# Exact input sums of a GRU kernel kept in SBUF instead of PSUM, a new order of VectorE's first items, and the router's condition products moved

**Trace summary.** The page is one execution under the profiler, slowest core; times in us unless marked ns, Lnnn a source line. Parts: engine busy times, 40 slices in busy tenths (PEclk is TensorE's granted clock), DMA queues, the critical chain, the costliest instruction groups (busy, mean ns, idle before and its releaser), DMA issues.

```text
span 74.9 us, 1874 instructions; the slowest of 8 cores (73.7 to 74.9 us)
## 1 busy us (share of the span) xinstructions
PE 68.3 (91%) x560; PEld 57.6 (77%) x560; DVE 57.8 (77%) x236; ACT 54.3 (72%) x225; POOL 9.5 (13%) x20
## 2 busy tenths in 40 slices
PE   5969699999999988999999999999899999999930
PEld 5955376578788748999999999999669888667800
DVE  0025989999999998998888899999962699988320
ACT  0728589999999999999999999999613594340000
POOL 6329302000000000000000000000006960000000
PEclk9999999999999999999999999999999999999998
DMA  0664930000000000000000000000000000000022
GB/s 0 166 205 70 343 129 9 4 4 0 0 0 0 9 0 0 0 0 4 0 0 9 4 0 0 0 0 0 9 0 4 0 0 0 0 0 0 0 77 72
DMA packets 1198, 2.10 MB, mean 28 GB/s; under 512 B 268, under 2 KB 1060, under 8 KB 1188
## 3 DMA queue, kind: packets, MB, share of 16 engines
q1 hardware_dynamic: 900, 1.74, 7.5%
q10 hardware_dynamic: 288, 0.24, 1.0%
HBM read 1.71 MB, written 0.26 MB: 26 GB/s over the span
## 4 chain that ended last, share of the span: by engine, by line
PE 59%; DVE 20%; issue 8%; DMA 6%; ACT 3%; DVEq 0%; ACTq 0%
PE bank L300 38%; PE bank L451 9%; DVE state_round L714 6%; DVE reset_round L706 6%; DMA w_in_sb<-w_in 6%; DVE update L710 6%; PE bank L508 5%; PE bank L502 3%; PE bank L495 1%; PE bank L467 1%; DVE x L719 1%; PE bank L361 1%; ACT cand L588 1%; DVE out_sb L824 1%; ACT cand L600 1%
## 5 line engine op out<-in xcount | busy, mean ns | idle before, releaser
L300 PE MATMUL bank<-state_full,w_rec_sb 128*128 128x128 f32 x112 | 18.9, 292 | 0.3 <-DVE state_full L714 0.2
L710 DVE SCALAR_TENSOR_TENSOR update<-z_gate,cand 128x128 f32<-128x128 f32 x60 | 16.9, 281 | 1.3 <-ACT cand L588 0.9
L600 ACT ACTIVATE cand<-bank 128x128 f32<-128x128 f32 x56 | 16.4, 294 | 1.1 <-PE bank L300 1.1
L597 ACT ACTIVATE z_gate<-bank 128x128 f32<-128x128 f32 x56 | 16.3, 291 | 0.0
L300 PEld LDWEIGHTS bank<-state_full,w_rec_sb 128*128 128x128 f32 x112 | 14.7, 190 | 1.1 <-ACT bank L610 0.3
L610 ACT ACTIVATE bank<-bank,bias_sum 128x256 f32<-128x256 f32 x28 | 12.7, 454 | 0.0
L714 DVE TENSOR_TENSOR_SCAN state_round<-z_gate,update 128x129 f16<-128x129 f32 x28 | 11.9, 424 | 0.1
L300 PE MATMUL bank<-state_round,w_rec_round 128*128 128x128 f16 x56 | 11.7, 220 | 0.3
L300 PE MATMUL bank<-reset_full,w_rec_sb 128*128 128x128 f32 x56 | 11.6, 288 | 0.4 <-ACT cand L600 0.4
L714 DVE TENSOR_TENSOR_SCAN state_full<-z_gate,update 128x129 f32<-128x129 f32 x28 | 11.7, 419 | 0.0
L300 PE MATMUL bank<-x_round,w_in_round 128*128 128x256 f16 x42 | 11.0, 280 | 0.6 <-ACT w_in_round L580 0.6
(11 more groups left out here) (95 smaller groups left out, 99.6 us busy)
## 6 DMA issues: line engine op xcount, KB each, us to landing
moe_w<-w_moe SPq DMA_DIRECT2D x1, 968.0 KB
x_sb<-x_t SPq DMA_DIRECT2D x2, 128.0 KB, 4.1
out_t<-out_sb SPq DMA_DIRECT2D x2, 128.0 KB, 2.9
w_in_sb<-w_in ACTq DMA_DIRECT2D x1, 195.0 KB, 4.2
w_rec_sb<-w_rec SPq DMA_DIRECT2D x1, 192.0 KB, 4.2
small_sb<-small ACTq DMA_DIRECT2D x1, 34.5 KB, 4.4
sel_sb<-selectors SPq DMA_DIRECT2D x1, 24.0 KB
```

Of the source, the lines that this page charges most:

```text
L300: return pe.matmul(dst, lhs, rhs, start=start, stop=stop, skip_group_check=True)
L597: return act.activation(z_gate[:, b:b + count, 1:SLOT], by_row(bank_of(Z, b, count)), ACT.Sigmoid)
L600: return act.activation(row_tokens(cand, b, count), bank_of(H, b, count), ACT.Tanh)
L710: return dve.scalar_tensor_tensor(out=update[:, b:b + count, 1:SLOT], in0=z_gate[:, b:b + count, 1:SLOT], scalar=1.0, in1=by_row(row_token ...
```

**Timings so far.**

| what | value |
|---|---|
| time, median of 3 runs | 76.75 us (76.47 to 77.0) |
| the profiled execution, its own time | 76.73 us |
| its span, slowest core | 74.9 us |
| spans of the 8 cores | 73.7 to 74.9 us |
| busy share of PE, DVE, ACT, POOL | 91%, 77%, 72%, 13% |
| busy in 20 to 22 us (float16 sweeps): PE, DVE, ACT | 2.00, 2.00, 1.95 us |
| busy in 38 to 42 us (float32 sweeps): PE, DVE, ACT | 4.00, 3.66, 4.00 us |
| granted TensorE clock in all stretches from 8 to 62 us | 1.00 |
| chain that ended last, by engine | PE 59%, DVE 20%, issue 8%, DMA 6%, ACT 3% |

**Reference program.**

```python
# x: (32, 128, 128) = batch, time, channel; one GRU over the rows, started from the state 'cond'
def step(H, xs):
    xz, xr, xh = xs                      # x @ Wx* + bx*, for all times at once
    Z = sigmoid(xz + H @ Whz.T + bhz)
    R = sigmoid(xr + H @ Whr.T + bhr)
    H_tilda = tanh(xh + R * H @ Whh.T + bhh)
    H_new = Z * H + (1.0 - Z) * H_tilda
    return H_new, H_new @ Whq.T + bhq
...
x = x + gru(x, cond)
# then a mixture of experts: one shared expert (silu, hidden 256), 8 routed experts
# (gelu, hidden 64 each), the top 2 by a router whose score is
s = sigmoid(x_flat @ router_w.T + t_emb @ router_t_w.T)
...
x = x + (shared_out + routed_out) / 3
```

**Patch.**

1. VectorE's first sweep: the updates of two rows stand together ahead of their scans, and the two first resets come earlier.
2. The exact input of R, Z and the candidate, with the bias, is written once to a new SBUF tile `in_full` by 12 ScalarE activations of a whole row (128 columns) in the float16 sweeps. Before, ScalarE wrote 4 rows of `in_high` and 4 of `in_low`, at other items.
3. GpSimd makes `in_high` and `in_low` from `in_full` with 4 instructions of 256 columns. The two TensorE products with the negated identity and that identity are gone.
4. The refills of R and Z in the float32 sweeps read `in_full` in SBUF with Copy and no bias operand. Before, they read PSUM with Identity and a bias operand.
5. The exact input products stand at other items.
6. The two router condition products of the first turn stand ahead of the last candidate product. Before, they came after it.

```diff
-KEEP_HIGH = {B + CB + b: b for b in range(B)}
-KEEP_REST = {2 * B + CB * c: c for c in range(CHUNKS)}
-KEEP_LOW = {item + B: b for item, b in KEEP_HIGH.items()}
-KEEP_EXACT = {3 * B + CB * (gate * B + b): (gate, b) for gate in (R, Z) for b in range(B)}
+EXACT_CAND = {B + 2 * c: c for c in range(CHUNKS)}
+KEEP_CAND = {B + 3 + 2 * b: b for b in range(B)}
+EXACT_GATE = {2 * B + 2 * (gate * B + b): (gate, b) for gate in (R, Z) for b in range(B)}
+KEEP_GATE = {4 * B - 1 + 2 * (gate * B + b): (gate, b) for gate in (R, Z) for b in range(B)}
...
+        in_full = sb("in_full", [P, GATES, N])
...
-        kept = {R: banks[6], Z: banks[7]}
-        in_ps = {gate: [kept[gate][:, c * CN:(c + 1) * CN] for c in range(CHUNKS)] for gate in kept}
-        cand_in = [banks[6], banks[7]]
+        exact_in = {R: banks[7], Z: banks[6], H: banks[6]}
...
             def exact_cand_input(c):
-                pe.matmul(cand_in[c][:, 0:CN], gate_cols(w_in_sb, H), tokens(x_sb, c), start=True, stop=True).then_inc(cand_in_done, 1)
-
-            def subtract_high(c):
-
-                pe.wait_ge(cand_high, (c + 1) * CB)
-                if c == 0:
-                    pe.wait_ge(ident_rounded, 2)
-                add(cand_in[c][:, 0:CN], ident_minus[:, :], tokens(in_high, c)).then_inc(cand_rest, 1)
+                pe.matmul(tokens(exact_in[H], c), gate_cols(w_in_sb, H), tokens(x_sb, c), start=True, stop=True).then_inc(exact_cand_done, 1)
...
-                if b == 0:
-                    pe.wait_ge(cand_low, CB if gate == R else B)
-                pe.matmul(row_tokens(kept[gate], b), gate_cols(w_in_sb, gate), row_tokens(x_sb, b), start=True, stop=True).then_inc(kept_done, 1)
+                if gate == Z and b == 0:
+                    pe.wait_ge(cand_kept, B)
+                pe.matmul(row_tokens(exact_in[gate], b), gate_cols(w_in_sb, gate), row_tokens(x_sb, b), start=True, stop=True).then_inc(exact_gate_done, 1)
...
+                if item in EXACT_GATE:
+                    exact_gate_input(*EXACT_GATE[item])
+                if item == ITEMS:
+                    pe.wait_ge(moe_loaded, 32)
+                    pe.wait_ge(cond_ready, 1)
+                    for c in range(CHUNKS):
+                        router_condition(c)
                 if item > B:
                     cand_of_item(item - 1)
...
-                if item == B:
-                    exact_cand_input(0)
                 if item == B + 1:
                     first_biases(1)
-                if item == B + 2:
-                    exact_cand_input(1)
-                if item in KEEP_REST:
-                    subtract_high(KEEP_REST[item])
-                if item in KEEP_EXACT:
-                    exact_gate_input(*KEEP_EXACT[item])
+                if item in EXACT_CAND:
+                    exact_cand_input(EXACT_CAND[item])
...
-                        act.wait_ge(kept_done, (gate + 1) * B)
+                        act.wait_ge(gate_kept, gate * B + (chunk_of(item) + 1) * CB)
                     c = chunk_of(item)
-                    act.activation(gate_bank[gate][c], in_ps[gate][c], ACT.Identity, bias=bias_of(gate)).then_inc(r_seeded if gate == R else z_seeded, 1)
-
-            def keep_cand(b, dst, low):
-
-                if low:
-                    act.wait_ge(cand_rest, b // CB + 1)
-                else:
-                    act.wait_ge(cand_in_done, b // CB + 1)
-                act.activation(row_tokens(dst, b), row_tokens(cand_in[b // CB], b % CB), ACT.Identity, bias=bias_of(H)).then_inc(cand_low if low else cand_high, 1)
+                    act.activation(gate_bank[gate][c], tokens(in_full[:, gate, :], c), ACT.Copy).then_inc(r_seeded if gate == R else z_seeded, 1)
+
+            def keep_row(gate, b):
+                return act.activation(row_tokens(in_full[:, gate, :], b), row_tokens(exact_in[gate], b), ACT.Identity, bias=bias_of(gate))
+
+            def keep_cand(b):
+
+                act.wait_ge(exact_cand_done, CHUNKS)
+                keep_row(H, b).then_inc(cand_kept, 1)
+
+            def keep_gate(gate, b):
+
+                act.wait_ge(exact_gate_done, (gate + 1) * B)
+                keep_row(gate, b).then_inc(gate_kept, 1)
...
-                    if item in KEEP_HIGH:
-                        keep_cand(KEEP_HIGH[item], in_high, False)
-                    if item in KEEP_LOW:
-                        keep_cand(KEEP_LOW[item], in_low, True)
+                    if item in KEEP_CAND:
+                        keep_cand(KEEP_CAND[item])
+                    if item in KEEP_GATE:
+                        keep_gate(*KEEP_GATE[item])
...
             weigh_of(0)
+            weigh_of(1)
             scan_of(0)
-            weigh_of(1)
             scan_of(1)
             weigh_of(2)
+            weigh_of(3)
+            reset_of_item(B)
             scan_of(2)
-            reset_of_item(B)
-            weigh_of(3)
+            reset_of_item(B + 1)
             scan_of(3)
-            reset_of_item(B + 1)
...
-            pool.tensor_scalar(ident_minus[:, :], ident_bf[:, :], -1.0, None, ALU.mult).then_inc(ident_rounded, 1)
...
+            for c in range(CHUNKS):
+                pool.wait_ge(cand_kept, (c + 1) * CB)
+                pool.tensor_copy(tokens(in_high, c), tokens(in_full[:, H, :], c)).then_inc(cand_high, 1)
+                pool.wait_ge(cand_high, c + 1)
+                pool.tensor_tensor(tokens(in_low, c), tokens(in_full[:, H, :], c), tokens(in_high, c).bitcast(F32), ALU.subtract).then_inc(cand_low, 1)
```

More of the change, by code:

```diff
@@ L102, in gru_moe_program @@
         ident_round = sb("ident_round", [P, P], F32R)
-        ident_minus = sb("ident_minus", [P, P], F32R)
         ident_bf = sb("ident_bf", [P, P], BF16)
@@ L181, in gru_moe_program @@
         ones_filled, ident_made, diagonal_ready, w_rec_r_rounded, w_rec_z_rounded, w_rec_h_rounded, ident_rounded = sem("ones_filled"), sem("ident_made"), sem("diagonal_ready"), sem("w_rec_r_rounded"), sem("w_rec_z_rounded"), sem("w_rec_h_rounded"), sem("ident_rounded")
-        first_done, cand_in_done, cand_high, cand_rest, cand_low, kept_done = sem("first_done"), sem("cand_in_done"), sem("cand_high"), sem("cand_rest"), sem("cand_low"), sem("kept_done")
+        first_done, exact_cand_done, cand_kept, cand_high, cand_low = sem("first_done"), sem("exact_cand_done"), sem("cand_kept"), sem("cand_high"), sem("cand_low")
+        exact_gate_done, gate_kept = sem("exact_gate_done"), sem("gate_kept")
         r_seeded, z_seeded = sem("r_seeded"), sem("z_seeded")
@@ L388, in seed_cand @@
                 if full:
-                    pe.wait_ge(cand_low, (chunk_of(item) + 1) * CB)
+                    pe.wait_ge(ident_rounded, 1)
+                    pe.wait_ge(cand_low, chunk_of(item) + 1)
                     seed_exact_cand(chunk_of(item))
@@ L415, in cand_of_item, with router_condition @@
                 recur(H, item % B, by_row(row_tokens(reset_of(item), item % B)), is_full(item)).then_inc(h_pre, 1)
+            def router_condition(c):
+                add(score_ps[c], ones[:, :], cond_router[:, c * CB:(c + 1) * CB, :], start=True)
             pe.wait_ge(diagonal_ready, R + 1)
@@ L456, in read_out @@
                 add(by_row(out_ps[c]), weights(W_Q), rows(state_end, c, 1, SLOT), stop=True).then_inc(y_done, 1)
-            def router_condition(c):
-                add(score_ps[c], ones[:, :], cond_router[:, c * CB:(c + 1) * CB, :], start=True)
             def router(turn, c):
@@ L518, in experts @@
             def experts(turn):
-                router_condition(0)
-                router_condition(1)
+                if turn == 1:
+                    for c in range(CHUNKS):
+                        router_condition(c)
                 read_out(turn, 0)
@@ L545, in experts @@
                 out_routed(turn, 1)
-            pe.wait_ge(moe_loaded, 32)
-            pe.wait_ge(cond_ready, 1)
             experts(0)
```

**Outcome.** The kernel now needs 0.8% less time.

The kernel took 76.11 us after the change, against 76.64 us before (medians of 20 runs each). The ratio is 0.992, with a 95% interval of 0.9899 to 0.9942. So it is faster by 0.4 to 0.8 us, where 2.4 us were forecast, and it lies above the range of 73.4 to 75.6 us. The profiled execution took 76.08 us, with spans of 72.9 to 74.2 us by core.

What follows compares the result with a forecast made beforehand. The prediction took ScalarE's refills, feeding a nearly full TensorE, to pace the float32 sweeps and VectorE the float16 sweeps. Gains of 1.7 + 0.4 + 0.4 - 0.1 = 2.4 us gave 74.3 us, between 73.4 and 75.6 us.

Steps and rivals of the forecast that it cites:

- GpSimd's four instructions cost little, as VectorE sets the pace there: Float16 sweeps: GpSimd's four instructions and four more ScalarE rows were together put at a cost of 0.1 us.
- ScalarE's added rows: Float16 sweeps: four more ScalarE rows, said to cost little, within 0.1 us shared with GpSimd's four instructions.
- The float32 sweeps: Refills without bias operand: 0.08 us back each, 0.16 per period; TensorE follows by 0.13, 1.7 us over about 13 periods.
- both refills of a period were counted: Float32 sweeps: two refills per period were said to lie in the loop that sets the pace, 0.16 us together.
- its way to a slower kernel: Float32 refills: reading SBUF lengthens each by 0.08 us, 26 add 2.1 us, giving 78.1 us; slower by over 1%: 0.03.
- The start: VectorE's first items: another update fills the 0.33 us wait, first resets come earlier; float16 sweeps keep about 0.4 us.
- The end: End of the sweeps: condition products moved into an idle stretch free about 0.4 us on the path to the residual.

**Why the prediction was wrong.**

**The step that failed.** The prediction took "GpSimd's four instructions cost little, as VectorE sets the pace there" and put 0.1 us on them together with ScalarE's added rows. This was the wrong way round: exactly because VectorE sets the pace in the float16 sweeps, what held VectorE up there was paid in full. GpSimd's two subtractions, with two inputs in SBUF, each ran beside a scan, whose inputs also lie in SBUF, and the scan took 0.95 us instead of 0.42. **This is the main cause of the small gain: with the two subtractions left out and all else of the change kept, every scan from item 13 on came 1.05 us earlier, and the kernel took 74.54 us instead of 76.11.** Of these 1.6 us, 1.05 us are the scans; the other 0.5 us are the output store, which landed 1.7 us after its issue instead of 3.2, in a trace where a transfer of 16 KB of instructions came ahead of it and not during it. ScalarE's copy into the same tile, beside the same scans, did no harm: it stayed in that run, and the scan beside it took 0.42 us.

The Trainium skill, on its page "SBUF — State Buffer", section "Who interferes with whom", says that "A DVE instruction with two SBUF inputs contends with a GpSimd instruction that reads SBUF", and that whichever is issued first blocks the other. The trace agrees on that: the subtraction started 0.12 us before the scan that was held up by 0.53 us, and a scan that started 0.01 us ahead of GpSimd's copy kept its 0.42 us. By the trace the loss was smaller than the GpSimd time that was left: 0.53 us where the subtraction had 0.65 us to run, and 0.09 us for an update at whose start the copy, which reads one tile, had 0.24 us to run. No run tells whether the subtraction's second input or its place makes it the dearer of the two.

**ScalarE's added rows.** They were put at next to nothing. With the eight row copies of R and Z left out, the scan of item 28 came 0.34 us earlier, and this was kept to the end. A copy between the sigmoids delays the z gate and the candidate that VectorE's update waits for: with one the z sigmoid started 0.40 us after that of R, without one 0.22 us. Together the float16 sweeps after item 7 lost 1.31 us against the kernel before (from 0.63 us ahead to 0.68 us behind), where 0.1 us was allowed: that is 1.2 us of the miss, the float32 sweeps below are another 0.8 us, and the start and the end gave 0.3 us more than was forecast. With subtractions and row copies both left out, these sweeps lost nothing (0.65 us ahead at item 7, 0.67 us at item 28).

**The float32 sweeps.** They were put at 0.13 us for each period of two items, 1.7 us in all; they gave 0.06 us and 0.89 us. That ScalarE's refills set the pace held; what one gives back, and how many of them lie in the loop, were off. First, the refill gave ScalarE back 0.06 us and not 0.08, counted from its start to the next start (0.36 before, 0.30 after). With a bias operand put back and the source still in SBUF this was 0.40 us: so leaving out the operand gave 0.10 us, and reading SBUF instead of PSUM took about 0.04 us of it back. The prediction had named that second effect as its way to a slower kernel, at 0.08 us. The kernel with both SBUF and the operand was slower than the one before, 77.21 us against 76.66. The Trainium skill's page "ScalarE: Activation LUTs", section "What ACT_TABLE_LOAD costs", gives about 93 ns for a pointer operand; the trace agrees, with 479 ns for the refill with the operand and 390 ns without.

Second, both refills of a period were counted, and only one lies in the loop. It can be followed in the changed kernel's timeline, on core 3:

```profile
30.97 0.39 ACT L603 ACTIVATE bank<-in_full 128x256 f32<-128x256 f32 x1
...
31.28 0.27 ACT L593 ACTIVATE cand<-bank 128x128 f32<-128x128 f32 x1
31.44 0.39 ACT L603 ACTIVATE bank<-in_full 128x256 f32<-128x256 f32 x1
...
31.62 0.39 PE L299 MATMUL bank<-reset_full,w_rec_sb 128*128 128x128 f32 x2
...
31.84 0.66 PE L299 MATMUL bank<-state_full,w_rec_sb 128*128 128x128 f32 x4
...
32.32 0.28 ACT L587 ACTIVATE r_full<-bank 128x128 f32<-128x128 f32 x1
...
32.54 0.28 ACT L590 ACTIVATE z_gate<-bank 128x128 f32<-128x128 f32 x1
...
32.72 0.38 ACT L603 ACTIVATE bank<-in_full 128x256 f32<-128x256 f32 x1
```

The refill of R (30.97) holds the tanh (31.28), the next candidate product waits for the tanh (31.62), the products of R and Z come after it in TensorE's queue (31.84), the two sigmoids read them (32.32, 32.54), and then comes the next refill of R (32.72). That is 0.31 + 0.34 + 0.22 + 0.48 + 0.22 + 0.18 = 1.75 us, the period. The refill of Z (31.44) stands beside the candidate product and not in this sum. The runs bear this out: with the bias operand back, both refills held ScalarE 0.10 us longer and the period grew by 0.09 us, which is one refill and not two. With refills of half the columns the period fell only by 0.06 us more, as TensorE's product then set when the tanh could start.

**The start.** The lead from VectorE's new order was put at 0.4 us; the changed kernel was 0.63 us ahead at item 7. The order alone, on the kernel before, gave 0.53 us there and at the last item, and took 75.89 us. This part was right in mechanism and sized a little low.

**The end.** The condition products in the idle stretch were put at 0.4 us. The last sweep's scans gave 0.45 us, from item 56 to item 59, all of it at item 59, and the read-out started 0.32 us after the last candidate product instead of 0.69. The kernel with the new order alone had none of this. This part was right.

The sum as measured: 0.63 - 1.31 + 0.89 + 0.45 = 0.66 us, by the scans, beside 0.53 us between the medians. The kernel without the subtractions and without the row copies of R and Z was 2.01 us ahead of the one before by the scans and took 74.58 us. That it comes near the 74.3 us of the prediction owes something to chance: the float32 sweeps gave 0.8 us less than was forecast and the start 0.2 us more, and some 0.3 us came from the output store, which the prediction didn't touch.

**What to carry to other kernels.**

Work moved to an idle engine is free only if it doesn't take something that the busy engine needs. Here, where VectorE set the pace, a two-input GpSimd instruction of 0.77 us on SBUF cost 0.53 us of the kernel's time; such an instruction is better placed where VectorE idles, or given to an engine that doesn't hold VectorE up. When an instruction that stands several times in a period is made shorter, follow the loop once round and count how often it lies in it before multiplying. And number the items by one instruction that both kernels share, as here the scans: the difference at each shows where time was won and lost, even when the sum is near nothing. And when a time falls by more than these differences say, look behind the last of them before putting it down to noise: here 0.5 us lay in the output store.

**What the runs showed of the hardware.**

- A scan of 128 x 129 values, both inputs float32 in SBUF, took 0.95 us instead of 0.42 when a GpSimd subtraction of 128 x 256 (0.77 us, both inputs in SBUF) had started 0.12 us before it. An update beside GpSimd's copy of the same size took 0.38 us instead of 0.29.
- An activation of 128 x 256 values into PSUM took 0.454 us from PSUM with a bias operand, 0.39 us from SBUF without one and 0.48 us from SBUF with one. From start to next start these were 0.36, 0.30 and 0.40 us. SBUF as the source was slower than PSUM by some 0.04 us in that last measure.
- The output store (2 pieces of 128 KB) landed 3.2 us after its issue in the changed kernel, where a 16 KB transfer of instructions started between its first and last packets, and 1.7 us after it without the subtractions, where that transfer had come before. It was so on all 8 cores, and the end of the span moved by 0.5 us with it.
